# Second attention: value groups among the first pair's queries, its softmax in the opening, rounds without a loop

**Profiler page.** The page is one execution under the profiler, slowest core; times in us unless marked ns, Lnnn a source line. Parts: engine busy times, 40 slices in busy tenths (PEclk is TensorE's granted clock), DMA queues, the critical chain, the costliest instruction groups (busy, mean ns, idle before and its releaser), DMA issues.

```text
span 1709.4 us, 26201 instructions
## 1 busy us (share of the span) xinstructions
PE 1666.9 (98%) x9420; PEld 1446.9 (85%) x9420; DVE 863.2 (50%) x1430; ACT 664.3 (39%) x1789; POOL 690.8 (40%) x505
## 2 busy tenths in 40 slices
PE   8999999999999999999979999999999999999997
PEld 7888888888888888888857887878888788888875
DVE  5543344433444334443443435766657556765673
ACT  6432233322333223332242222566546546554551
POOL 4622343223432234322254343554435435453442
PEclk9999999999999999999999999999999999999998
DMA  5110110101101011010001111110011110100101
GB/s 205 53 52 28 52 52 25 52 28 52 52 25 52 28 52 52 25 52 28 20 25 56 50 38 41 51 49 25 32 43 39 44 38 31 43 27 26 50 13 49
DMA packets 30898, 74.99 MB, mean 44 GB/s; under 512 B 5776, under 2 KB 10256, under 8 KB 30832
## 3 DMA queue, kind: packets, MB, share of 16 engines
q1 hardware_dynamic: 30832, 74.10, 12.8%
HBM read 71.99 MB, written 2.10 MB: 43 GB/s over the span
## 4 chain that ended last, share of the span: by engine, by line
PE 93%; POOL 2%; DVE 2%; ACT 1%; issue 1%; DMA 1%; SPq 0%; DVEq 0%; ACTq 0%; POOLq 0%
PE banks L55 27%; PE banks L57 26%; PE banks L56 26%; PE banks L469 3%; PE banks L452 3%; PE banks L1515 3%; PE banks L461 2%; PE banks L1522 1%; DMA rawV<-in_x_wV 1%; PE banks L206 0%; ACT xT_hi L215 0%; POOL rstd L178 0%; DVE resid L1239 0%; PE banks L512 0%; DVE xT_lo L220 0%
## 5 line engine op out<-in xcount | busy, mean ns | idle before, releaser
L937 POOL TENSOR_TENSOR x_probs<-x_probs,x_inv 128x512 f32<-128x512 f32 x64 | 66.6, 1041 | 462.2 <-DVE x_inv L778 462.2
L1946 POOL TENSOR_TENSOR g_swapped<-g_swapped,rawB 128x512 f32<-128x512 f32 x80 | 103.7, 1299 | 181.8 <-ACT g_swapped L1653 181.7
L631 ACT COPY x_pT<-banks 128x512 f32<-128x512 f32 x64 | 37.5, 587 | 336.0 <-PE banks L461 336.0
L55 PE MATMUL banks<-wtV_hi,cT_lo 128*128 128x256 f32 x512 | 145.3, 284 | 0.0
L57 PE MATMUL banks<-wtV_hi,cT_hi 128*128 128x256 f32 x512 | 144.9, 283 | 0.0
L56 PE MATMUL banks<-wtV_lo,cT_hi 128*128 128x256 f32 x512 | 144.8, 283 | 0.0
L786 DVE COPY x_k<-banks 128x512 f32<-128x512 f32 x60 | 41.5, 692 | 135.6 <-PE banks L57 135.6
L786 DVE COPY x_v<-banks 128x512 f32<-128x512 f32 x60 | 41.5, 691 | 127.7 <-PE banks L57 127.7
L55 PE MATMUL banks<-wtV_hi,g_att_lo 128*128 128x512 f32 x256 | 105.0, 410 | 0.0
L623 ACT ACTIVATE x_probs<-x_probs,x_top 128x128 f32<-128x128 f32 x256 | 99.3, 392 | 13.0 <-DVE x_top L769 13.0
L55 PE MATMUL banks<-wtO_hi,x_att_lo 128*128 128x512 f32 x256 | 103.3, 404 | 0.0
(11 more groups left out here) (232 smaller groups left out, 4866.6 us busy)
## 6 DMA issues: line engine op xcount, KB each, us to landing
rawV<-in_x_wV SPq DMA_DIRECT2D x16, 512.0 KB, 3.2
rawO<-in_x_wO SPq DMA_DIRECT2D x16, 512.0 KB, 3.9
rawO<-in_g_wQ SPq DMA_DIRECT2D x16, 512.0 KB, 3.2
rawV<-in_g_wO SPq DMA_DIRECT2D x16, 512.0 KB, 3.2
rawA<-in_x_wA SPq DMA_DIRECT2D x15, 512.0 KB, 4.6
rawB<-in_x_wB SPq DMA_DIRECT2D x15, 512.0 KB, 3.2
rawA<-in_f_gu SPq DMA_DIRECT2D x5, 512.0 KB, 3.3
rawB<-in_f_gu SPq DMA_DIRECT2D x5, 512.0 KB, 3.3
```

The costliest lines, as they stand in the source:

```text
L55: pe.matmul(out, w[1], x[0], start=start, stop=False)
L937: pool.tensor_tensor(probs[:, part, :], probs[:, part, :], rows, ALU.mult).then_inc(probs_ready, 1)
L1946: pool.tensor_tensor(part, part, sin[:, :].unsqueeze(1).to_broadcast([P, HB, P]), ALU.mult)\
```

**Starting point.**

| what | value |
|---|---|
| median of three runs | 1712.2 us (1711.76 to 1714.85) |
| the profiled execution, its own time | 1711.17 us |
| its span in the trace | 1709.4 us |
| TensorE busy | 1666.9 us (98%), 9420 matmuls |
| VectorE busy | 863.2 us (50%) |
| ScalarE busy | 664.3 us (39%) |
| GpSimd busy | 690.8 us (40%) |
| mean granted TensorE clock | 0.994 |

**Computes.**

```python
q = (query @ Wq).reshape(b, t, h, d)
k = (key @ Wk).reshape(b, t, kv_h, d)
v = (value @ Wv).reshape(b, t, kv_h, d)
q = apply_rope(q)
k = apply_rope(k)
...
logits = jnp.einsum('btkgd,bTkd->bkgtT', q, k).astype(jnp.float32)
logits = logits * ATTN_MULT
logits = MAX_ATTN_VAL * jnp.tanh(logits / MAX_ATTN_VAL)
...
weights = jax.nn.softmax(logits, axis=-1).astype(query.dtype)
attn = jnp.einsum('bkgtT,bTkd->btkgd', weights, v)
attn = attn.reshape(b, t, h * d)
return attn @ Wo
```

**Modification.** In the opening, the first pair's four query projections are issued between the turns of the norm and the value groups; value groups 2 and 3 move behind the second and the fourth query projection. The first pair's scores, its tanh, logits, exponentials, inverses and normalising are in the opening too, as are the splits of the next query, key and output weights into high and low parts, whose loads are issued ahead of the rounds. The mask rows are made in the opening. A one-column activation at its start loads ScalarE's table for the exponential. The order of PSUM banks in the opening follows the new sequence numbers. The first pair's own body is gone, and the other 15 bodies are written out with constants instead of two of the rounds in a loop. In order the pieces below are of the core, the sequence, the loop, SyncE, TensorE, ScalarE (two), VectorE and GpSimd.

```diff
+    def load_table(self, function):
+
+        self.nc.scalar.activation(self.unread[:, :], self.power[:, 0:1], function)
...
+        FIRST_AT = dict(zip((0, 1, V_AT, V_AT + 1, 2, 3, V_AT + 2, 4, 5, V_AT + 3), range(10)))
...
-            for u in range(4):
-                body(0, u, u == 0, False)
-            with engine.Fori(1, ROUNDS - 1) as r:
+            for r in range(ROUNDS):
                 for u in range(4):
-                    body(r, u, False, False)
-            for u in range(4):
-                body(ROUNDS - 1, u, False, u == 3)
+                    if r or u:
+                        body(r, u, r == ROUNDS - 1 and u == 3)
...
+            load("O", 0)
+            load("Q", 1)
+            load("K", 1)
...
-                value(0, 2)
+                weights_ready("Q", 0)
+                pe.wait_ge(norm2.lo_ready, HB)
+                query(0, 0, 0)
                 norm2.turn(pe, 5)
                 norm2.turn(pe, 6)
+                query(0, 0, 1)
+                norm2.turn(pe, 7)
+                value(0, 2)
+                pe.wait_ge(norm2.lo_ready, B)
+                query(0, 0, 2)
+                scores(0, 0, rope_of(0, 0, 1, 0))
+                scores(0, 1, rope_of(0, 0, 1, 0))
+                query(0, 0, 3)
                 value(0, 3)
-                norm2.turn(pe, 7)
-                pe.wait_ge(norm2.lo_ready, HB)
+                scores(0, 2, rope_of(0, 0, 1, 1))
+                scores(0, 3, rope_of(0, 0, 1, 1))
...
+                core.load_table(ACT.Exp)
...
-                value_hi(0, 2)
                 norm2.high(act, 5)
                 norm2.normalise(act, 7)
+                swap_query(0)
                 norm2.high(act, 6)
+                swap_query(1)
+                norm2.high(act, 7)
+                weights("O", 0, before.hooks["down_done"])
+                value_hi(0, 2)
+                swap_query(2)
+                tanhs(0, 0)
+                tanhs(0, 1)
+                exps(0, 0)
+                swap_query(3)
+                weights("Q", 1, (proj_ready, seq(0, 0, Q_AT[0] + 3) + 1))
+                exps(0, 1)
                 value_hi(0, 3)
-                norm2.high(act, 7)
+                tanhs(0, 2)
+                tanhs(0, 3)
+                exps(0, 2)
+                exps(0, 3)
+                weights("K", 1, (proj_ready, seq(0, 0, 1) + 1))
...
+                mask_rows()
+                cos_part(2)
+                norm2.low(dve, 6)
+                cos_part(3)
+                norm2.low(dve, 7)
+                add_part(2)
+                add_part(3)
                 value_lo(0, 2)
-                norm2.low(dve, 5)
-                norm2.low(dve, 6)
+                cos_part(4)
+                dve.wait_ge(cap_ready, 1)
+                dve.wait_ge(mask_ready, 1)
+                logits(0, 0)
+                logits(0, 1)
+                add_part(4)
+                inverse(0, 0)
+                cos_part(5)
+                add_part(5)
+                inverse(0, 1)
                 value_lo(0, 3)
-                norm2.low(dve, 7)
+                logits(0, 2)
+                logits(0, 3)
+                inverse(0, 2)
+                inverse(0, 3)
...
+                norm2.factors(pool, 4)
+                weights_early.split_lo(pool, (GROUPED_BUFFER["Q"],))
+                for b in range(5, B):
+                    norm2.factors(pool, b)
+                rotate_sin(2)
+                rotate_sin(3)
+                weights("O", 0)
+                rotate_sin(4)
+                normalise(0, 0)
+                rotate_sin(5)
+                weights("Q", 1)
+                for j in range(1, 4):
+                    normalise(0, j)
+                weights("K", 1)
```

More of the change, by code:

```diff
@@ L88, in __init__ @@
         self.row = self.sb(ctx, "row", [P, D])
+        self.unread = self.sb(ctx, "unread", [P, 1])
     def sb(self, ctx, name, shape, dt=F32):
@@ L1180, in last_down @@
             down_batch(pe, FULL, 0, b)
+        down_done = (proj_ready, seq_down(FULL, 7) + 1)
         def gates_done(pe):
@@ L1363, in grouped_attention_phase @@
         V_AT = 14
+        FIRST_AT = dict(zip((0, 1, V_AT, V_AT + 1, 2, 3, V_AT + 2, 4, 5, V_AT + 3), range(10)))
         ROPES = 20
         ROPE_AT = (0, 6, 10, 16)
-        def is_first(r, u):
-            return isinstance(r, int) and r == 0 and u == 0
         def seq(r, u, at):
-            if is_first(r, u):
-                return at if at < Q_AT[0] else (at + 4 if at < OUT_AT[0] else at - V_AT + 2)
+            if r == 0 and u == 0:
+                return FIRST_AT[at]
             return PER * r - 8 + at
@@ L1455, in load, with body @@
                     .then_inc(raw_in[kind], DMA)
-            def body(r, u, first, last):
-                final_round = isinstance(r, int) and r == ROUNDS - 1
+            def body(r, u, last):
+                final_round = r == ROUNDS - 1
                 if not last:
@@ L1482, in weights_ready, with project @@
                 pe.wait_ge(w_lo[kind], n + 1)
-            def project(s, at, kind, slot, half):
+            def project(s, kind, slot, half):
                 src = cT if kind == "K" else xT
@@ L1489, in project @@
                     col = (slot * DC + c) * P
-                    mm = product(pe, banks[:, at % PROJ_BANKS, :], [w[:, col:col + P] for w in wt[kind]],
+                    mm = product(pe, banks[:, s % PROJ_BANKS, :], [w[:, col:col + P] for w in wt[kind]],
                                  [x[:, c, half * HALF:(half + 1) * HALF] for x in src], c == 0, c == DC - 1)
@@ L1503, in value @@
                     for c in range(DC):
-                        mm = product(pe, banks[:, (V_AT + n) % PROJ_BANKS, t * 256:(t + 1) * 256],
+                        mm = product(pe, banks[:, s % PROJ_BANKS, t * 256:(t + 1) * 256],
                                      [x[:, c, tok(2 * n + t)] for x in cT],
@@ L1507, in value, with scores @@
                 mm.then_inc(proj_ready, 1)
-            def scores(p, j, rope, first):
+            def scores(p, j, rope):
                 pe.wait_ge(rope_done, rope + 1)
-                if not first:
+                if p:
                     pe.wait_ge(att_lo, nth_quarter(p, j, 1))
@@ L1536, in output_batch, with query, body @@
                 output_products(pe, r, u, b)
-            def body(r, u, first, last):
+            def query(r, u, n):
+                project(seq(r, u, Q_AT[u] + n), "Q", n % 2, n // 2)
+            def body(r, u, last):
                 p = 4 * r + u
                 before_kv = (u - 1) // 2 % 2
-                if u in K_AT and not first:
+                if u in K_AT:
                     weights_ready("K", 2 * r + u // 2)
                     for half in range(2):
-                        project(seq(r, u, K_AT[u] + half), K_AT[u] + half, "K", 0, half)
+                        project(seq(r, u, K_AT[u] + half), "K", 0, half)
@@ L1545, in body @@
                 weights_ready("Q", p)
[L1546 to L1572, removed]
+                query(r, u, 0)
+                query(r, u, 1)
+                turn(p - 1, 0)
+                turn(p - 1, 1)
+                query(r, u, 2)
@@ new lines, in body @@
+                pe.wait_ge(proj_free, seq(r, 0, V_AT + 3) - (PER if u == 0 else 0) + 1)
+                pv(p - 1, 0, before_kv)
+                turn(p - 1, 2)
+                pv(p - 1, 1, before_kv)
+                turn(p - 1, 3)
+                query(r, u, 3)
+                weights_ready("O", p - 1)
+                pv(p - 1, 2, before_kv)
+                output_batch(r, u, 0)
+                scores(p, 0, rope_of(r, u, 1, 0))
+                pv(p - 1, 3, before_kv)
+                output_batch(r, u, 1)
@@ L1573, in body @@
                 for j in range(1, 4):
-                    scores(p, j, rope_of(r, u, 1, j // 2), first)
-                    if not first and j < 3:
+                    scores(p, j, rope_of(r, u, 1, j // 2))
+                    if j < 3:
                         output_batch(r, u, j + 1)
[L1577 to L1580, removed]
+                for b in range(4, B):
+                    output_batch(r, u, b)
@@ L1581, in body @@
+                if u == 0:
                     values(r)
@@ L1586, in key @@
                 def key(half):
-                    project(seq(0, 0, half), half, "K", 0, half)
+                    project(seq(0, 0, half), "K", 0, half)
                 last_down(pe, 0)
@@ L1644, in exps, with swap @@
                 e.then_inc(exp_done, 1)
-            def swap(s, at, nth, first):
+            def swap(s, nth):
                 act.wait_ge(proj_ready, s + 1)
-                if not (isinstance(nth, int) and nth < 2):
+                if nth >= 2:
                     act.wait_ge(rope_done, nth - 1)
                 h = P // 2
[L1652 to L1657, removed]
+                nc.scalar.copy(swapped[0:h, nth % 2, :], banks[h:P, s % PROJ_BANKS, :])
```

(130 more changed lines are left out.)

34 lines of the change are left out of this document (11 added, 23 removed).

**After the run.** Change in run time: -0.17%.

The kernel with the change takes 1709.92 us (median of 20, 1708.54 to 1712.29) where the kernel before takes 1713.26 us (median of 20, 1709.65 to 1715.86): ratio 0.9983, 95% interval 0.9976 to 0.9989. It is about 3 us faster, and 7.2 us slower than the 1702.7 us that was forecast.

The account below looks back on a forecast made before the run. TensorE was taken to bound the kernel, so only idle time and slow stretches could be won: 6.8 + 1.4 + 2.5 = 10.7 us, less about 1.2 us for new waits. Expected 9.5 us less: 1702.7 us, range 1699.5 to 1708.0.

Parts of the forecast that it names:

- 6.8 us of data waits: Around the first pair: TensorE's waits of 3.7 us (rotated query) and 3.1 us (low part of turned probabilities) should go.
- 1.4 us of slow scores: First pair: sixteen score matmuls took 3.32 us where the sixteen before took 1.95; about 1.4 us to be removed.
- 2.5 us won at the loop's step: Second attention's loop: waits of 1.7 and 0.8 us between turns; written-out rounds have no step back, up to 2.5 us.
- 1.2 us given back to new waits: Last two scores hang on rotation queued on ScalarE; next projection may wait some 1 us for GpSimd's split; about 1.2 us.
- the 3.7 us wait for the last rotated query: Around the first pair, TensorE waited 3.7 us for it before two of the scores; the new order should remove this.
- the wait of 3.1 us for the low part of the turned probabilities: Around the first pair, TensorE waited 3.1 us for the first such low part; the new order should remove this.
- The two clock means that the prediction read, 0.87 and 0.96: Around the first pair and at the loop's step: the granted clock fell to these while TensorE idled.
- the strongest way to the other side: Some six further stretches of straight code each cost TensorE 2.5 us waiting for instructions: adds 15 us, about 1717.7 us; slower 0.06.

**Why the prediction was wrong.**

The prediction said 1702.7 us, 9.5 us less: 6.8 us of data waits and 1.4 us of slow scores won in the opening, 2.5 us won at the loop's step, 1.2 us given back to new waits. The measured gain is about 3 us. Two steps failed: the length of TensorE's own products, which the sum put at nothing, and the wait that was to go in the opening.

**The main cause: a four-byte tile that moved all the others.** The prediction said that TensorE bounds the kernel and that no product is added or removed. Its sum held only waits and clock; that the products keep their length was assumed without a reason. The change adds a one-column tile, the target of ScalarE's early table load, ahead of the tiles of all three stages, and so moves them by 32 bytes, off their multiples of 64. Products that load their 128 stationary columns from the moved tiles then follow each other in 233 ns instead of 229. Added alone to the kernel before, the unused tile made it slower, ratio 1.0019 (1.0010 to 1.0029). The changed kernel with the tile behind all others took 1704.82 us, ratio 0.9941 against the 0.9983 of the change as it is, with intervals that do not meet; in the profiles the first stage, the second and the rounds are 1.3, 1.0 and 2.4 us shorter, 4.6 us together. 1704.82 us lies in the range of 1699.5 to 1708.0 that the prediction gave. With the split of the next weights on GpSimd held as well (next point) the kernel took 1702.86 us; that this is so near the forecast 1702.7 us is in part luck, as the loop's step brought more than its term and the wait for the rotated query did not go as foreseen.

**"I take back about 1.2 us for new waits": mis-sized, 3.9 us.** The prediction took the 3.7 us wait for the last rotated query as gone and allowed 1.2 us for new ones. It named the right place, the last two scores behind the fourth query's rotation, but thought of the queue on ScalarE, and of the weight split as something that comes after. GpSimd starts the split as soon as its sine is done, at the moment at which VectorE starts the add that the scores wait for. VectorE's add of the last rotated half took 2.81 us instead of 0.68, TensorE waited 2.6 us, and the sixteen score matmuls ran in 3.33 us at a mean granted clock of 0.58 instead of 2.05 us, another 1.3 us. (That stretch at the lower clock does not follow each time: with the tile moved behind the others, the same wait of 2.6 us was followed by scores of 2.05 us at 1.00.) With the split held until the add was done, the add took 0.69 us, the wait 0.5 us and the scores 2.05 us, and the opening became 2.0 us shorter (ratio 0.9958, 0.9945 to 0.9971). The trace of before already had the same meeting: there too an add of 2.82 us stood beside a split that had begun 0.08 us earlier,

```profile
1105.29 2.82 DVE L1791 TENSOR_TENSOR g_q<-g_turned_by,g_swapped 128x512 f32<-128x512 f32 x1 [0.66 <-POOL g_swapped L1946]
```

```profile
1105.21 2.35 POOL L1934 TENSOR_TENSOR wtO_lo<-rawO,wtO_hi 128x1024 fp32r<-128x1024 f32 x1
```

and by the length of the add, 2.82 us instead of 0.69, some 2.1 of the 3.7 us wait were this. The new order kept it. The Trainium skill's page "SBUF — State Buffer", section "Who interferes with whom", states that a VectorE instruction with two SBUF inputs and a GpSimd instruction that reads SBUF exclude each other, the second waiting until the first is finished; the trace agrees, with an add that began 0.08 us after the split and ended 0.54 us after it.

**The 6.8 us of waits and 1.4 us of slow scores:** the wait of 3.1 us for the low part of the turned probabilities went entirely, that of 3.7 us fell to 2.6, and the slow scores stayed. The two clock means that the prediction read, 0.87 and 0.96, are one stretch at the lower clock, and it did not begin while TensorE idled: the clock was still 1.00 up to 1108.0 us and had a mean of 0.58 over the scores from 1108.16 us on. The opening gained 3.9 us of the 7.0 that the sum makes net. Of the missing 3.1 us, 2.7 are the point above (3.9 less the 1.2 allowed). What the other 0.4 us are no run separates; the unused tile alone added nothing to the opening (64.41 us against 64.39).

**The loop's step, 2.5 us:** right in mechanism, a little small. Written out alone, the rounds lost 3.2 us in the trace (38.80 us became 35.62 us at the step), 0.7 us more than the 2.5 us of idle time. The matmuls of a stream overlap, and the two waits, counted from the end of a record, leave out that overlap: from start to start they cost 3.1 us. TensorE was not held up by the longer code: in that run it has no wait in the rounds, and every other body behind the first pair's kept its length within 0.02 us. So the strongest way to the other side, that straight code makes an engine wait for its instructions, did not come about.

**The part behind the last scores.** It is the same code in all eight profiles. It took 68.5 to 68.7 us in the four in which its mean granted clock was 0.93, and 69.5 to 70.4 us in the four in which it was 0.90. Kernels with and without the change stand on both sides, so the 70.4 us in the profile of the changed kernel against 68.5 us before are not shown to be the change's doing.

**What stays open.** The first stage was 1.2 us longer with the unused tile added to the kernel before than in the changed kernel, with its tiles at the same addresses. Most of it lies in products neither of whose operands moved: those that stream the context followed each other in 228.8 ns there and in 227.8 ns in the changed kernel, those that stream the transposed inputs in 228.6 and 228.1 ns (some 700 distances each). No run explains that. Nor does any run show what sets the level of the clock behind a wait.

**What to carry to other kernels.**

When a change adds a tile, however small, look where it pushes the tiles behind it, and compare the spacing of unchanged matmuls in stages that it does not touch. A scratch column belongs behind the tiles that TensorE loads, or is widened until they start on multiples of 128 bytes: with a tile of 64 bytes in the same place the changed kernel took 1701.48 us, ratio 0.9927. When VectorE's next add of two SBUF tiles is on the path, see what GpSimd begins at that moment: a hold of 0.8 us on the split won 2.0 us in the opening, of which 1.3 us were scores at full clock, and 1.5 us where the scores already ran at full clock. And when TensorE is never idle but its busy time has grown, ask for the length of one product before asking for waits.

**What the runs showed of the hardware.**

The spacing of matmuls of 512 columns depends on the address at which the tile of their stationary operand starts, the 128 columns that are loaded; the address of the moving operand, the 512 streamed columns of the weights, was the same in all these runs. Means in ns, by the start of the loaded tile in bytes:

| loaded tile | odd multiple of 32 | odd multiple of 64 | multiple of 128 |
|---|---|---|---|
| attention outputs, first stage | 233.1 to 233.3 | 229.0 to 229.1 | 227.3 |
| hidden units | 232.9 to 233.2 | 229.2 to 229.3 | 226.9 |
| attention outputs, rounds | 233.3 to 233.5 | 230.5 to 230.6 | 228.8 |

The last column is one profile, the others three and four. Products on the transposed inputs, with both operands on multiples of 128 in every kernel here, took 227.2 to 227.4 ns in the second stage. The order was seen with 512 streamed columns only: the first stage's scores of 128 columns, both of whose operands moved, followed each other in 112.0 ns in every case. The record of the loading did not grow: 187.7 ns with the hidden units on an odd multiple of 32, 188.1 and 188.0 ns on the other two. Why TensorE is slower from such starts no run shows; only these three kinds of address were run. The Trainium skill's page "TensorE: Matmul & The Clock Gate", section "Back-to-back issue gap", gives N / 2.4 + 2.5 ns for an isolated matmul at the higher clock, by which 512 columns come to an estimate of 216 ns, and about 131 ns a matmul for a stream of loads and matmuls of 512 columns; the spacings measured here are above both, and the measurement decides.

The one step of the hardware loop cost TensorE 3.2 us, and 4.0 us in the profile in which the granted clock fell behind it (39.77 us for a pair that took 35.77 us elsewhere in that profile). After the same wait of 2.6 us the granted clock fell to the lower of its two levels (1.2 GHz) in two of the three profiles that have it and not in the third: the scores behind it took 3.33 us in the changed kernel (mean granted clock 0.58) and 3.79 us with the wide tile (0.50), but 2.05 us with the tile behind the others (1.00).
